# Two queued products, the copies and squares of a chunk and two steps of VectorE placed one block later in the routing chunk

### Which function is being tuned?

```python
h = tok(x)                                  # patches of x (128, 750, 32) times W: (128, 92, 128)
h = h + attention(layernorm(h))             # 8 heads; its flat result is (tokens, 1024) @ Wlt
h = h + ffn(layernorm(h))

def ffn(t):                                 # t: 11,776 tokens x 128, 8 experts, 2 per token
    gates = softmax(t @ Wr + br)
    top_vals, top_idx = top_k(gates, 2)
    top_vals = top_vals / top_vals.sum(-1)
    for e in range(8):
        y = relu(t @ W1[e] + b1[e]) @ W2[e] + b2[e]
        out = out + combine[:, e:e + 1] * y
```

### Which lines change?

It changes no operation, only the place of some among the blocks of the routing chunk. TensorE's `count` of the chunk before comes after the turn of block 1 (was 0), and `turn_h` after the turn of block 2 (was 1). ScalarE's copies of the logits and rows come after its copy of block 2 (was 1), its squares after blocks 3 and 4 (were 2 and 3). On VectorE, the variance step stands ahead of the low half of block 5 (was 4), and `rows_of`, which stood behind `weigh` after the low half of block 0, stands after the low half of block 1. `take_logits`, the first maximum and its mark move from steps 5 and 6 to step 6; VectorE has nothing else between these steps, so their order is the same.

```diff
--- before.py
+++ after.py
@@ ScalarE, chunk @@
                     if more:
                         keep_aTh(c + 1, j)
-                    if j == 1:
+                    if j == 2:
                         keep_logits(c)
                         keep_res(c, q)
-                    if j in (2, 3):
-                        keep_squares(c, q, j - 2)
+                    if j in (3, 4):
+                        keep_squares(c, q, j - 3)
@@ VectorE, chunk @@
                 keep_h1(c, i, q)
                 for j in range(AC):
-                    if j == 4:
+                    if j == 5:
                         keep_var2(c)
                     if more and j < HL:
                         keep_aTl(c + 1, j)
                     if j == 0 and after_first:
                         step_no[0] = CHOSEN
                         weigh(c - 1, 1 - q)
+                    if j == 1 and after_first:
                         rows_of(c - 1, 1 - q)
@@
-                    if j == 5:
+                    if j == 6:
                         take_logits(c, q)
                         largest(c, 0)
-                    if j == 6:
                         first_of_equals(c, 0)
                         mark_first(c)
                         without_first(c)
@@ TensorE, chunk @@
                     if more and j < AC:
                         turn_a(c + 1, j, 1 - q)
-                    if j == 0 and (not isinstance(c, int) or c > 0):
+                    if j == 1 and (not isinstance(c, int) or c > 0):
                         count(c - 1)
-                    if j == 1:
+                    if j == 2:
                         turn_h(c, q)
                     if more and j >= LAG_P:
                         project(c + 1, j - LAG_P)
```

### Where does the old version spend its time?

One profiled execution on the slowest core, in us unless ns is written; L12 is line 12 of the kernel. 1 busy time (PEld: TensorE's weight loads), 2 busy tenths in 40 slices (PEclk: granted clock), 3 DMA queues, 4 the chain that ended last, 5 costly groups with the idle time before them and its releaser, 6 DMA issues.

```text
span 1500.0 us, 31857 instructions
## 1 busy us (share of the span) xinstructions
PE 1411.0 (94%) x7840; PEld 1129.2 (75%) x7840; DVE 1183.4 (79%) x3192; ACT 1022.9 (68%) x2311; POOL 800.7 (53%) x902
## 2 busy tenths in 40 slices
PE   5899999999999999999998999999969999999994
PEld 4677888888888888888886767777747888888871
DVE  2989898988989898989896788888856665666655
ACT  2687787887788887878886777777744555555540
POOL 1675444444444444444442487777765566565661
PEclk9999999999999999999999999999979999999997
DMA  3424222222222222222214788767657776776679
GB/s 85 154 78 148 78 90 82 85 90 77 91 75 91 83 101 78 91 79 87 86 71 161 262 283 293 241 235 238 230 195 266 241 241 241 245 250 239 244 277 376
DMA packets 137046, 249.59 MB, mean 166 GB/s; under 512 B 31888, under 2 KB 95008, under 8 KB 134048
## 3 DMA queue, kind: packets, MB, share of 16 engines
q1 hardware_dynamic: 115760, 209.63, 40.1%
q0 software_dynamic: 14368, 32.25, 6.8%
q10 hardware_dynamic: 6864, 7.09, 1.3%
HBM read 100.78 MB, written 92.56 MB: 129 GB/s over the span
## 4 chain that ended last, share of the span: by engine, by line
PE 74%; DMA 8%; DVE 7%; issue 4%; POOL 2%; ACT 2%; SPq 1%; DVEq 0%; ACTq 0%; POOLq 0%
PE bank L362 15%; PE bank L363 13%; PE bank L364 13%; PE pair_ps L1552 9%; PE bank L1483 5%; PE bank L1577 5%; DMA hch<-h_scratch 4%; DMA sorted_scratch<-trow,posi 2%; PE bank L1617 2%; PE pair_ps L364 2%; PE pair_ps L363 2%; PE pair_ps L362 2%; PE bank L1682 2%; PE bank L1707 2%; PE bank L1473 1%
## 5 line engine op out<-in xcount | busy, mean ns | idle before, releaser
L652 POOL TENSOR_TENSOR prob<-expo,inv 92x368 f32<-92x368 f32 x256 | 204.6, 799 | 392.4 <-DVE inv L1153 392.4
L822 POOL DMA_INDIRECT y_scratch<-ytok,tin x212 | 206.6, 975 | 141.7 <-issue 72.3
L795 POOL DMA_INDIRECT sorted_scratch<-trow,posi x184 | 180.6, 981 | 72.6 <-issue 55.0
L1552 PE MATMUL pair_ps<-z,xnT 128*92 128x368 f32 x512 | 200.1, 472 | 0.0
L1146 DVE TENSOR_REDUCE peak<-pair_ps 92x4 f32<-92x368 f32 x256 | 135.9, 531 | 71.9 <-PE pair_ps L1552 71.7
L862 ACT ACTIVATE z<-bank 128x368 f32<-128x368 f32 x254 | 121.1, 477 | 62.9 <-PE bank L364 55.7
L901 ACT ACTIVATE w2s<-bank 128x368 fp32r<-128x368 f32 x256 | 122.5, 478 | 47.5 <-PE bank L364 43.5
L908 ACT ACTIVATE expo<-cent 92x368 f32<-92x368 f32 x256 | 130.3, 509 | 31.5 <-DVE cent L1158 28.4
L1173 DVE TENSOR_TENSOR w2s<-bank,w2s 128x368 fp32r<-128x368 f32 x256 | 136.0, 531 | 5.4 <-ACT w2s L901 2.6
L1009 ACT ACTIVATE hid_h<-bank 128x512 fp32r<-128x512 f32 x106 | 63.4, 598 | 110.0 <-PE bank L364 110.0
L1158 DVE TENSOR_TENSOR cent<-pair_ps,peak 92x368 f32<-92x368 f32 x256 | 136.3, 532 | 1.0
(11 more groups left out here) (242 smaller groups left out, 3970.5 us busy)
## 6 DMA issues: line engine op xcount, KB each, us to landing
ax_scratch<-val SPq DMA_DIRECT2D x64, 736.0 KB, 3.5
arow<-ax_scratch SPq DMA_DIRECT2D x23, 2048.0 KB
w1t<-w1s SPq DMA_DIRECT2D x53, 512.0 KB, 3.0
w2t<-w2s SPq DMA_DIRECT2D x53, 512.0 KB, 3.0
tin<-sorted_scratch SPq DMA_DIRECT2D x53, 260.0 KB
xin<-in_x_dram SPq DMA_DIRECT2D x32, 372.0 KB
ywide<-y_scratch SPq DMA_DIRECT2D x32, 256.0 KB, 9.0
h_scratch<-hP SPq DMA_DIRECT2D x32, 184.0 KB, 5.1
```

What stands on the lines that cost most here:

```text
L652: nc.gpsimd.tensor_tensor(prob[:, k % 2], expo[:, k % 2], inv[:, k % 2].unsqueeze(2).to_broadcast([S, HH, S]), ALU.mult).then_inc(prob_kep ...
L795: pool.indirect_dma_start(out=sorted_dram, out_offset=bass.IndirectOffsetOnAxis(ap=posi[:, q, choice, r:r + 1], axis=0), in_=trow[:, q, ch ...
L822: pool.indirect_dma_start(out=y_dram, out_offset=bass.IndirectOffsetOnAxis(ap=tin[:, b, r, D:D + 1].bitcast(I32), axis=0), in_=ytok[:, b % ...
L1552: mm(score_ps[k % 2][0:S, 0:GT], xnT[:, q, b * S:(b + 1) * S], z[:, b, half * HH:(half + 1) * HH, :], start=True, stop=True).then_inc(scor ...
```

### How long did it take before?

| | |
|---|---|
| median of 3 runs | 1507.75 us (1502.66 to 1508.65) |
| the profiled execution | 1502.02 us, span 1500.0 us |
| TensorE matmul busy | 1411.0 us (94%) |
| VectorE busy | 1183.4 us (79%) |
| ScalarE busy | 1022.9 us (68%) |
| GpSimd busy | 800.7 us (53%) |
| the 23 `keep_h1` of VectorE (L1204), first to last start | 833.8 to 1096.6 us |
| stretch 857 to 954 us (97 us) | TensorE 89.41, VectorE 81.69, ScalarE 72.60, GpSimd 76.54 us busy, DMA share 0.83 |
| stretch 954 to 1090 us (136 us) | TensorE 127.98, VectorE 111.92, ScalarE 99.69, GpSimd 99.88 us busy, DMA share 0.68 |

### What was predicted before the run?

No engine alone was taken to bound the routing chunks: TensorE, GpSimd's 11.68 us program and the mask-to-mask dependence were all near the period. Late +3 us and early +1 us summed to +3 to +4 us: 1511 us, range 1500 to 1521.

### What happened to the run time?

Run time stayed within half a per cent, up by 0.44%.

The changed kernel takes 1513.87 us (median of 39 runs, 1509.93 to 1517.86) against 1507.7 us before (39 runs, 1502.66 to 1513.85). The ratio is 1.0044, 95% interval 1.0037 to 1.0051: slower by 6.2 us in the medians.

The account below looks back on a forecast made before the run.

Parts of the forecast that it names:

- The path: Late chunks: block 1's low half makes row numbers 0.6 us later, scatters and power follow; about 0.25 us a chunk.
- The slack: Between the end of GpSimd's power (1031.24) and VectorE's taking it up (1031.71): some 0.4 us that absorbs delay.
- The early chunks: Routing chunks whose loads keep the DMA engines 0.83 busy: half the late chunks' loss, +1 us.
- the late chunks: The twelve or so late routing chunks: later row numbers cost +3 us in all.
- the squares would hide under the scatters: ScalarE's later squares were expected to hide under the same GpSimd scatters; no cost given.
- The gain on TensorE: Removed TensorE waits: at most about 0.7 us a chunk, of which GpSimd's 11.68 us allows only about 0.1.
- The rival: GpSimd's 0.78 us gap absorbs the row numbers' wait, giving 1499 us; faster by over 0.5% had chance 0.19.
- The rival's other half: The removed TensorE waits shorten each routing chunk by 0.4 us.
- The sum: Late chunks' +3 us and early chunks' +1 us together: +3 to +4 us.

### Why was the prediction right?

The main cause of the loss is that GpSimd's power, which normalizes the chunk and so stands ahead of some 20 dependent VectorE steps to the mask, starts 0.58 us later after the change (7.12 us after the chunk's `keep_h1` instead of 6.54, mean of twelve late chunks). VectorE's first step that uses it, `shift`, now waits for it in every late chunk, 7.4 us over 11 of them, where in the same stretch it waited in none. From that step to the next chunk's `keep_h1` it takes 4.0 us in every profile, so what delays it makes the period longer. Moving the power ahead by one scatter in the changed kernel, with nothing else undone, brought 1513.87 us down to 1507.45 us, the time of the kernel before (ratio to it 0.9999, 0.9988 to 1.0010). The same move in the kernel before changed nothing (1.0000, 0.9991 to 1.0009). In the early chunks, with more loads, this cause is at work too, but how much of their loss is its own wasn't isolated.

**The path was the right one.** The prediction said that the low half of block 1, put ahead of the row numbers, makes these 0.6 us later; that GpSimd's first scatters and its power follow; and that 0.4 us of slack ahead of VectorE's use of the power takes up part. Measured, the row numbers end 0.59 us later, the power starts 0.58 us later, its use 0.24 us later. The forecast was 0.25 us a chunk, and the late period grew from 12.01 to 12.28 us, 3.2 us over twelve periods where +3 was forecast. The prediction's own numbers, 0.6 less 0.4, give 0.2 and not 0.25. What they leave out makes up for it: 0.09 us lie between the power's end and its use even when VectorE stands waiting (8.16 and 8.25 us after the change), so of the 0.43 us before (7.58 and 8.01) only 0.34 could absorb anything, and 0.58 less 0.34 is 0.24.

**The slack was real.** It was read off one chunk: power done at 1031.24, used at 1031.71, right behind another VectorE operation. In the kernel before with the power one scatter earlier, it started 0.68 us earlier and its use only 0.08 us, all of which comes from the last of the twelve chunks; over the other eleven the mean period stayed at 11.90 us.

**The early chunks were the mis-sized term.** The prediction gave them +1 us, half the late rate, on the ground that the loads bound them. In the two profiles the seven periods from the 4th to the 10th grew by 4.6 us; the timed difference of 6.2 us, less 3.2 us of the late chunks and 0.6 us of the first three, leaves about 2.4 us as an estimate, if nothing changed outside the routing stage. It isn't a matter of one execution: the seven periods took 88.7, 87.9 and 87.6 us in the profiles of the three slower orders (the whole change, the change with the row numbers put back, the row numbers moved alone), and 84.1 us in the kernel before, 84.9 us in it with the power one scatter earlier and 84.7 us with row numbers, squares and variance step all put back in the changed kernel. So the term was +1 and the runs show some 2.4 to 4.6 us. Between late loads the early chunks waited for the power like the late ones (8.1 us in 9 chunks from 857 to 970 us, against 0.9 us in 2 before), and late loads came on top. How much of the early loss is each wasn't isolated.

**That the squares would hide under the scatters held only because the row numbers were late too.** In the changed kernel they do hide: the variance step behind them ends at 5.97 us after `keep_h1`, 1.15 us ahead of the power. With the row numbers alone put back, the kernel took 1515.97 us (ratio 1.0048, 1.0033 to 1.0063), no better than the whole change: the squares, behind a copy that waits for the projection of block 1, then ended at 6.78 us after `keep_h1`, and the power waited for the variance, 9.1 us over 11 chunks. (The variance step's own later place, behind the low half of block 4, gives the same moment within 0.02 us, and no run separates the two.) With the row numbers alone moved, it took 1512.45 us (1.0027, 1.0018 to 1.0036). With row numbers, squares and variance step all back, it took 1508.56 us (1.0008, 0.9998 to 1.0018). So two ways lead to the late power, and the second opens only when the first is shut: with the row numbers in front of it, block 1's low half is late, and with it the copy that squares and low half of block 4 wait for. The prediction priced the first way, which is the one that the whole change takes; that the squares hide is right only as long as the first way is taken.

**The gain on TensorE was there, and hidden.** The prediction allowed up to 0.7 us a chunk of removed waiting and let all but 0.1 of it be swallowed by GpSimd's program, put at 11.68 us. That reading was wrong: 11.68 us is the period of that chunk, wait included. Ahead of its first scatter stand 0.78 us where 0.30 stands between the others, so the program itself takes about 11.2 us as an estimate from these rows, and with the power one scatter earlier in the changed kernel five of the twelve late periods measured 11.26 or 11.27 us. Part of the waiting was not removed but moved: the projection of block 1 waited 7.0 us over 11 chunks, now that of block 2 waits 5.9 us, and the wait for the mask rose from 3.8 to 5.8 us, since TensorE comes to it a turn further ahead. What was gained is that VectorE ends the low half of block 5, the last thing ahead of the power's use, at 7.47 us instead of 8.01 us after `keep_h1`. The power, ending at 8.16 us, hid this. The trace analysis page of the Trainium skill (Perfetto Trace Analysis, Optimization Strategies) advises, when the matmul engine idles, to optimize the engines that block the critical path. This case agrees: one move on GpSimd took 6.4 us out of the changed kernel, while `count`, `turn_h` and the copies, one block later by themselves, left the time where it was (ratio 1.0008, 0.9998 to 1.0018).

**The rival** was 1499 us, by GpSimd's 0.78 us gap ahead of a chunk's first scatter absorbing the later row numbers. The gap didn't absorb them: in the chunk looked at it grew to 1.46 us. It never was slack. The first scatter starts 0.80 to 0.82 us behind the end of the row numbers in each of the twelve late chunks, before the change and after it. The rival's other half has something in it: once the power is out of the way, the changed order has late periods of 11.75 us, 0.26 us shorter than the kernel before and 0.17 us shorter than the kernel before with the power moved as well (11.92 us). In that profile the seven early periods took 86.9 us, 2.8 us more than before, and the two nearly cancel.

**What was luck.** The sum was +3 to +4 us where 6.2 was measured: the late chunks came out right, and of the early ones' loss less than half was in it. The range, 1500 to 1521 us, held a gain of 8 us as well as a loss of 13, so that 1513.87 us lies in it says little of the mechanism; the steps above do. The slowdown of 0.44% came close to the edge of the band within 0.5% that had the highest chance.

### What carries over to other kernels?

When an operation moves, ask what its engine's in-order program starts next, and follow that to the step that the period waits for; here a 0.6 us shift on VectorE counted because GpSimd's second scatter stood ahead of its power. Read the slack at the join as the time between a result's end and its first use, and see what the user was doing until then: slack is worth its length and no more, less what lies between result and use even when the user stands waiting (0.09 us here). The time from one start to the next is a period and holds waits; take them out before calling it an engine's own program. Undoing one part of a change and finding no gain doesn't clear that part, since with it undone another way may open that is just as long; do the part alone as well, and move the step where the two ways meet.

### What was unexpected of the hardware?

A late load was followed by the lower clock. In the 7th chunk of the changed kernel's profile TensorE stood idle for 2.13 us ahead of its first turn, and then ran at the lower clock. The row of TensorE, then three stretches (length, busy time of each engine, granted clock, DMA share, GB/s):

```profile
912.57 1.49 PE L1617 MATMUL bank<-ident,arow 128*128 128x128 f32 x8 [2.13 <-DMA hch<-h_scratch]
```

```profile
912.00:914.00 2.00, 1.43 (x10) 1.44 (x10) 0.70 (x2) 0.96 (x4) 1.66 (x2) 0.78 0.58 150
914.00:916.00 2.00, 2.00 (x12) 2.00 (x11) 1.93 (x10) 1.46 (x3) 1.70 (x3) 0.50 0.93 295
916.00:918.00 2.00, 2.00 (x13) 1.83 (x13) 1.86 (x8) 0.69 (x2) 0.31 (x2) 0.87 0.85 311
```

From 914 to 916 us the granted clock was 0.50, the lower of its two levels (1.2 GHz), and that chunk took 14.02 us; the same chunk took 12.23 us before, at a clock of 1.00 throughout, with 0.46 us of idle time at that place. The longer idle time, 1.67 us, makes up nearly all of the 1.79 us between the two, so as far as these two chunks show, the lower clock itself added little. After idle times of 1.65 us and 1.35 us in other chunks of the same profile the clock stayed at 1.00. In the run with the power one scatter earlier the same chunk idled for 2.95 us, the clock was 0.50 from 910 to 912 us, and it took 15.04 us. How often this happens in the timed runs isn't known.

An indirect scatter holds GpSimd's program whatever waits behind it: 0.97 us each with 0.30 us between, while their data land some 7.3 to 7.7 us later in the chains that the profiles of the kernel before and the changed one show. The DMA page of the Trainium skill (DMA: Bandwidth & Descriptors, SWDGE vs HWDGE vs iDMA) says that for DMAs issued from GpSimd software on its cores computes the descriptors; the rows agree in that the engine is busy at each one. One scatter moved past the power could so bring it forward by up to 1.27 us; measured were 0.55 us in the changed kernel and 0.68 us in the kernel before, since from there on the power waited for the variance.
